# Graph network, first layer: accumulating transfers into four tables in place of a sort by source tile

## The chip, the core and the metric

One core of one Trainium2 chip runs the whole program. TensorE (PE) multiplies, VectorE (DVE), ScalarE (ACT) and GpSimd (POOL) work element by element, SyncE (SP) issues transfers. The metric is the device time of one execution in microseconds; less is better.

## The reference

`x` has 3125 nodes of 256 values, and there are 50,000 edges `src -> dst`, sorted by `dst`. Four layers follow one another, each with a layer norm and a ReLU ahead and a residual addition behind. Only the first is rewritten by the change:

```python
h = jnp.maximum(_layernorm(x, axis=-1), 0.0)
# rows = src, columns = dst
h = (h * norm0) @ weight
gathered = edge_vals[:, None] * h[dst]
rst = jax.ops.segment_sum(gathered, src, num_segments=N_NODES) + bias
x = x + jax.nn.relu(rst)
```

So each edge takes the row of its `dst` in `h`, times the edge's weight, and adds it to the row of its `src`. The second layer is two graph attentions (four heads, then one), the third keeps the 32 largest values of each row and takes means over edges into `dst`, the fourth is a four-head attention. These three sum by `dst`, in the order in which the edges are stored.

## The kernel before

Nodes are cut into NT = 25 tiles of 128 (NP = 3200 rows), edges into C = 392 chunks of 128, to which come 24 chunks for the tile borders that lie inside a chunk: CX = 416. Engines run their own lists of instructions and wait on semaphores; a block ends when all engines are through. The stages, in order of time:

- **Load** (L217 to L290). Edges, `x`, weights; a test of whether `dst` is sorted; statistics of the norm.
- **Preparation** (one block, L466). DVE turns edge numbers into floats, tile numbers, places of tile borders and masks of runs; PE transposes them in between; SP stores `dst_padded` and `low_rows` (the seven low bits of each number) to DRAM and reads back the first and last of each chunk (L513 to L518), which DVE awaits ahead of L594. Beside it the node table is computed for the first 13 of 25 tiles: ACT norms a tile, PE transposes it, ACT copies, PE multiplies by the weight, ACT copies twice, POOL splits each row into three bf16 parts, `parts0`. It has one PSUM bank each way.
- **Ranks** (second block, L642). A counting sort by the tile of `src` in four sublists: DVE makes 25 masks, PE counts them in 26 pieces, DVE scans (L724), POOL masks, DVE reduces (L716). The result is `rank_i`, the DRAM row to which each edge's row is sent. The other 12 tiles of the node table are made here.
- **Expansion and sums** (third block, L744; "units" of 8 chunks, 52 of them). SP loads the low bits, spread over the partitions; DVE turns them into masks of fp8 (L894, stored in DRAM as `one_hots` for the later layers) and of bf16 (`hot_e`, L899); PE multiplies the chunk's mask by the three parts of its `dst` tile (L1118), ACT scales by the edge weight (L864), and POOL scatters the 128 rows of the chunk, with the source number behind each (L907), to `sent` in DRAM (L872). Once a sublist of 104 chunks has landed, its 128 sorted steps are read back (`back`, L853), DVE compares source numbers with rows of the tile (`hot_a`, L1040), PE multiplies (L1125), and DVE adds to `x_sb` (L1051). A plan spreads the 384 steps of the first three sublists over the later units; the 128 of the last come behind the last unit. Last, L1074 does the ReLU and the residual addition.
- **Later layers.** `project` makes a layer's node table (L1219). In attention layers `look_up` finds each edge's logits: PE multiplies masks by the logit parts of 25 tiles (L1500), DVE masks by the tile (L1434), POOL folds the upper half of the tiles onto the lower (L1457), DVE reduces (L1426), while POOL gathers the first 72 chunks of rows. `aggregate_rows` sums by `dst`: POOL gathers the 128 rows of a chunk from DRAM (L1308) into a ring of 72 slots, ACT scales them per head (L1697), DVE makes the masks of four chunks in one instruction (L1714), PE multiplies (L1749), DVE adds (L1735). POOL gathers again into a slot when SP passes on that it is free (L1685).

## Time and profile before

| | |
|---|---|
| median of 3 runs | 3802.39 us (3802.2 to 3811.82) |
| the profiled execution | 3812.3 us, its span 3811.1 us |
| busy, share of the span | PE 61%, DVE 60%, POOL 58%, ACT 38% |
| mean granted TensorE clock | 0.759 |

How to read it: no engine is full over the span, since the stages have different limits; a stage is read from its own stretch, and within it from the waits. Busy time of a group of instructions is their union, the mean is that of one. "Idle before" is the time in which the engine stood still ahead of them, by what ended it; "issue" is time for which the profile shows no awaited event. A clock of 1.0 is 2.4 GHz, one of 0.5 is 1.2 GHz.

### The profile page before, as it was taken

Reading aid. Unit: us, or ns where it says so; the run is one execution under the profiler, and the core shown is the slowest. Engines: PE = TensorE matmul, PEld = TensorE weight load, DVE = VectorE, ACT = ScalarE, POOL = GpSimd, SP = SyncE. Lnnn points to the kernel's source line nnn. Section 1 sums busy time; section 2 is a strip of 40 time slices with the busy share of each in tenths; the row PEclk is TensorE's granted clock in tenths of the full one; section 3 lists DMA queues with packets and bytes.
Section 4 is the critical chain, followed back from the end, with each engine's and each line's share of the span. In section 5 each row is a group of like instructions: output and inputs, shape, how many; then the busy total and the mean of one; then the engine's idle time right before and its main releaser. Section 6 shows DMA issues by size and latency. Waiting matters only on the chain. (4 is left out here: it accounts for less than half of the span.)

```text
span 3811.1 us, 57338 instructions
## 1 busy us (share of the span) xinstructions
PE 2343.2 (61%) x11420; PEld 1401.3 (37%) x11420; DVE 2289.2 (60%) x5259; ACT 1431.6 (38%) x4779; POOL 2208.2 (58%) x2409
## 2 busy tenths in 40 slices
PE   4454666666766367773736777347777756367772
PEld 2233434444346333331624433123333346233331
DVE  4843555555767766656547655684444557766555
ACT  2232222222032199985334333220000032199883
POOL 2476554445008577773367777127777718577773
PEclk8676787778987599876659777566667777599876
DMA  2054665555625133332633333113333325133333
GB/s 49 14 163 160 184 182 173 178 172 170 184 88 168 50 96 103 101 103 77 201 98 103 102 103 102 51 53 104 101 104 104 103 84 159 44 102 102 101 104 103
DMA packets 285048, 432.96 MB, mean 114 GB/s; under 512 B 56485, under 2 KB 221284, under 8 KB 284772
## 3 DMA queue, kind: packets, MB, share of 16 engines
q0 software_dynamic: 95232, 261.03, 22.2%
q1 hardware_dynamic: 161768, 146.25, 13.6%
q10 hardware_dynamic: 27772, 22.75, 1.9%
q8 instruction: 82, 1.34, 0.1%
q14 instruction: 194, 1.59, 0.1%
HBM read 345.00 MB, written 84.83 MB: 113 GB/s over the span
## 5 line engine op out<-in xcount | busy, mean ns | idle before, releaser
L1308 POOL DMA_INDIRECT ring<-table,gidx_d x1568 | 1533.9, 978 | 856.6 <-POOLq L1150 371.3
L1749 PE MATMUL ps<-ring,hot 128*128 x3328 | 1297.4, 511 | 548.1 <-ACT ring L1697 217.3
L1735 DVE TENSOR_TENSOR acc<-acc,ps 128x265 f32 (+2 forms) x1664 | 710.4, 427 | 704.4 <-PE ps L1749 622.9
L1749 PEld LDWEIGHTS ps<-ring,hot 128*128 128x128 f32 x3328 | 671.4, 234 | 1173.7 <-issue 1117.4
L1697 ACT ACTIVATE ring<-ring,edge_aux 128x64 f32<-128x64 f32 (+1 forms) x3528 | 965.0, 355 | 297.0 <-DMA ring<-table,gidx_d 289.4
L872 POOL DMA_INDIRECT sent<-rows,rank_i x416 | 419.7, 1009 | 353.6 <-ACT rows L864 275.9
L1125 PE MATMUL ps_a<-back,hot_a 128*128 128x256 f32 x1024 | 388.9, 475 | 255.1 <-DVE hot_a L1040 250.4
L864 ACT ACTIVATE rows<-ps_e,w_x 128x256 f32<-128x256 f32 x416 | 194.5, 474 | 588.8 <-PE ps_e L1118 575.1
L1051 DVE TENSOR_TENSOR x_sb<-x_sb,ps_a 128x256 f32 x512 | 215.9, 422 | 174.9 <-PE ps_a L1125 162.5
L1125 PEld LDWEIGHTS ps_a<-back,hot_a 128*128 128x128 f32 x1024 | 186.6, 226 | 361.7 <-DVE hot_a L1040 351.1
L1714 DVE TENSOR_TENSOR hot<-iota,local_d 128x512 f32<-128x512 f32 x416 | 286.1, 688 | 15.3 <-issue 15.3
L1259 ACT ACTIVATE dev<-var 128x25 f32<-128x25 f32 x3 | 0.7, 226 | 730.7 <-DVE var L154 730.7
L1500 PE MATMUL ps_s<-parts,hot_s 128*128 128x100 bf16 (+1 forms) x3528 | 212.6, 224 | 82.1 <-DVE picked L1434 79.0
L1118 PE MATMUL ps_e<-parts,hot_e 128*128 x1176 | 233.6, 332 | 28.9 <-DVE hot_e L899 16.0
L1500 PEld LDWEIGHTS ps_s<-parts,hot_s 128*128 128x128 fp8e4 x3528 | 186.8, 114 | 90.2 <-issue 89.7
L1434 DVE TENSOR_TENSOR picked<-ps_s,hot_hi 128x400 f32<-128x400 f32 (+1 forms) x245 | 186.2, 783 | 36.0 <-PE ps_s L1500 25.5
L1040 DVE TENSOR_SCALAR hot_a<-iota,step_f,back 128x128 f32<-128x128 f32 x512 | 185.1, 368 | 14.4 <-DMA back<-sent 13.7
L1118 PEld LDWEIGHTS ps_e<-parts,hot_e 128*128 128x128 bf16 x1176 | 139.5, 119 | 134.2 <-issue 78.0
L1219 PE MATMUL prod<-W_sb,f_t 128*128 128x264 f32 (+2 forms) x400 | 132.3, 457 | 0.0
L907 DVE COPY rows<-src_x 128x8 f32<-128x8 f32 x52 | 9.2, 179 | 198.1 <-DMA sent<-rows,rank_i 198.1
L1426 DVE TENSOR_REDUCE at_src<-picked 128x208 f32 (+1 forms) x245 | 87.6, 360 | 65.8 <-POOL picked L1457 61.9
L1457 POOL TENSOR_TENSOR picked<-picked 128x192 f32<-128x192 f32 x196 | 104.3, 545 | 34.6 <-DVE picked L1434 31.8
(301 smaller groups left out, 1733.2 us busy)
## 6 DMA issues: line engine op xcount, KB each, us to landing
back<-sent SPq DMA_DIRECT2D x512, 130.0 KB, 2.5
ring<-table,gidx_d POOLq DMA_INDIRECT x1568, 2.8
hot_s<-one_hots SPq DMA_DIRECT2D x147, 128.0 KB, 2.5
hot_d<-one_hots ACTq DMA_DIRECT2D x147, 128.0 KB, 2.7
low<-low_rows SPq DMA_DIRECT2D x98, 128.0 KB, 4.2
one_hots<-hot SPq DMA_DIRECT2D x98, 128.0 KB, 3.8
sent<-rows,rank_i POOLq DMA_INDIRECT x416, 3.6
table<-h_sb SPq DMA_DIRECT2D x10, 640.0 KB, 3.3
```

The lines of the kernel that those rows point to most:

```text
L864: act.activation(rows[:, i % S, 0:F], ps_e[i % 3][:, 0:F], ACT.Copy, scale=w_x[:, i:i + 1]).then_inc(row_made, 1)
L872: pool.indirect_dma_start(out=sent, out_offset=bass.IndirectOffsetOnAxis(ap=rank_i[:, i:i + 1], axis=0), in_=rows[:, i % S, :], in_offset= ...
L1051: dve.tensor_tensor(x_sb[:, bass.ds(t, 1), :], x_sb[:, bass.ds(t, 1), :], ps_a[j % 3][:, 0:F].unsqueeze(1), ALU.add).then_inc(added, 1)
L1118: last = nc.tensor.matmul(ps_e[i % 3][:, 0:F], hot_of, of, start=(k == 0), stop=(k == 2))
L1125: nc.tensor.matmul(ps_a[j % 3][:, 0:F], hot_a[:, j % HOT, :], back[:, j % SA, 0:F], start=True, stop=True).then_inc(product, 1)
L1308: pool.indirect_dma_start(out=ring[:, c % SLOTS, 0:F], out_offset=None, in_=table, in_offset=bass.IndirectOffsetOnAxis(ap=gidx_d[:, c:c + ...
L1434: dve.tensor_tensor(picked[:, at, :, :, :].rearrange("p c h t -> p c t h"), ps_s[n % BANKS][:, 0:G * W].rearrange("p (c t h) -> p c t h", ...
L1500: last = nc.tensor.matmul(ps_s[at][:, g * W:(g + 1) * W], hot_s[:, r, (j * G + g) * P:(j * G + g + 1) * P].bitcast(fp8), parts[:, k, :, :] ...
L1697: last = act.activation(ring[:, s, h * ch:(h + 1) * ch], ring[:, s, h * ch:(h + 1) * ch], ACT.Copy, scale=aux[:, c, h:h + 1])
L1714: dve.tensor_tensor(hot[:, b % 2, :, :], iota[:, :].unsqueeze(1).broadcast_to([P, STEP_C, P]), local_d[:, STEP_C * b:STEP_C * (b + 1)].uns ...
L1735: dve.tensor_tensor(acc[:, bass.ds(t, 1), 0:W], acc[:, bass.ds(t, 1), 0:W], ps[n % B][:, 0:W].unsqueeze(1), ALU.add).then_inc(added, 1)
L1749: nc.tensor.matmul(ps[n % B][:, 0:W], hot[:, b % 2, n % STEP_C, :], ring[:, bass.ds(slots[n % B], 1), 0:W].rearrange("p o w -> p (o w)"), ...
```

## The change

First layer. The sort is gone: no `rank_i`, no `sent`, no sums by tile, no `parts0`. In its place stand four DRAM tables `sums` of NP + 128 rows. SP fills them in the load block, the first with the bias and the others with zeros, from two SBUF rows repeated (13.6 MB in all). The node table stays in SBUF as fp32, `table0`, and all 25 tiles of it are made in the preparation block, with two PSUM banks each way.

For each chunk, DVE makes three matrices of 128 x 128: `hot_w` (the edge's row in its `dst` tile, times its weight), `same` (which edges of the chunk have the same source; `src_b` holds the chunk's source numbers in every partition, read from DRAM 1024 at a time) and, from `same` and a lower triangle, the count of earlier edges with the same source (`found`). PE multiplies `hot_w` by `same` into `mix`, which sums the edges of one source; ACT copies it; PE multiplies `mix` by the tile of `table0`; ACT copies the 128 rows. POOL issues one indirect transfer with an addition to the chunk's table, chunk i to table i mod 4: the rows go to their source's row, a repeated source's to a spare row behind the table. Before transfer i POOL waits until that of i - 4, into the same table, has landed. The ring of rows in SBUF has 8 places in place of 16. Behind the block, a new one waits for the last landings, reads all four tables (13.1 MB), adds them in four parts, and does the ReLU and the residual addition.

Look-up, all attention layers: the folding on POOL is gone; DVE's reduction reads 25 tiles in place of 13, one piece behind the masking in place of three.

Aggregation, all four: the masks of four chunks are made with four instructions of 128 columns in place of one of 512.

The diff, cut to its core (renamed temporaries, the shifted plan of the list-making `extras` and the removed helpers left out):

```diff
-    KS = 4
-    SC = CX // KS
-    SJ = SC + NT - 1
-    J = KS * SJ
-    WM = F + 4
-    PIECES = 26
-    PW = KS * NT * SC // PIECES
...
+    SUMS = 4
...
-    S = 2 * GROUP
+    S = GROUP
...
-    sent = nc.dram_tensor("sent", (CX * P, WM), fp32, kind="Internal").ap()
+    src_padded = nc.dram_tensor("src_padded", (EP,), fp32, kind="Internal").ap()
+    sums = [nc.dram_tensor(f"sums_{n}", (NP + P, F), fp32, kind="Internal").ap() for n in range(SUMS)]
...
+                    sp.dma_start(start_row[:, :], row_broadcast(a["L0_gnn_bias"])).then_inc(start_in, 16)
+                    sp.wait_ge(loaded, 20 * 16)
+                    sp.wait_ge(start_in, 16)
+                    for n in range(SUMS):
+                        first = (start_row if n == 0 else zero_row)[:, :].unsqueeze(1).broadcast_to([P, NT + 1, F])
+                        sp.dma_start(sums[n].rearrange("(t p) f -> p t f", p=P), first).then_inc(sums_set, 16)
...
-                    table_act(act, 0, T1, ps_t, ps_h, table)
+                    for t in range(NT + 2):
+                        if t < NT:
+                            if t >= 4:
+                                act.wait_ge(turned_x, t - 3)
+                            act.activation(normed[:, t % 4, :], x_sb[:, t, :], ACT.Relu, bias=shift[:, t:t + 1], scale=rstd[:, t:t + 1]).then_inc(norm_made, 1)
+                        if 1 <= t <= NT:
+                            u = t - 1
+                            act.wait_ge(turned_x, u + 1)
+                            if u >= 2:
+                                act.wait_ge(product, u - 1)
+                            act.activation(f_t[:, u % 2, :], ps_t[u % 2][:, 0:F], ACT.Copy).then_inc(f_ready, 1)
+                        if t >= 2:
+                            u = t - 2
+                            act.wait_ge(product, u + 1)
+                            act.activation(table0[:, u, :], ps_h[u % 2][:, 0:F], ACT.Copy, scale=norm[:, u:u + 1]).then_inc(taken, 1)
...
+                    sp.dma_start(src_padded.rearrange("(b q p) -> q b p", b=QB, p=P),
+                                 rows_f[:, 0, :].rearrange("q (b p) -> q b p", p=P)).then_inc(stored, 16)
...
+                    tiles(0, 7)
...
+                    tiles(15, NT)
...
-            with ExitStack() as st, nc.Block() as block:
-                ps = banks(st, "place", 4)
...
+                    def load_src(q):
+                        if q >= 3:
+                            sp.wait_ge(same_made, GROUP * (q - 2))
+                        sp.dma_start(src_b[:, q % 3, :], row_broadcast(src_pieces[q, :])).then_inc(src_in[q % 3], 16)
...
+                    for i in range(CX + 1):
+                        if i < CX:
+                            act.wait_ge(mixed, i + 1)
+                            if i >= 3:
+                                act.wait_ge(expanded, i - 2)
+                            act.activation(mix[:, i % 3, :], ps_m[i % 2][:, 0:P], ACT.Copy).then_inc(mix_put, 1)
+                        if i >= 1:
+                            k = i - 1
+                            act.wait_ge(expanded, k + 1)
+                            if k >= S:
+                                act.wait_ge(row_out[k % S], 16 * (k // S))
+                            act.activation(rows[:, k % S, :], ps_e[k % 3][:, 0:F], ACT.Copy).then_inc(row_made, 1)
...
+                    pool.wait_ge(sums_set, 16 * SUMS)
                     for i in range(CX):
                         if i % GROUP == 0:
-                            pool.wait_ge(src_put, i // GROUP + 1)
+                            pool.wait_ge(addressed, i // GROUP + 1)
+                        if i >= SUMS:
+                            pool.wait_ge(row_out[(i - SUMS) % S], 16 * ((i - SUMS) // S + 1))
                         pool.wait_ge(row_made, i + 1)
-                        pool.indirect_dma_start(out=sent, out_offset=bass.IndirectOffsetOnAxis(ap=rank_i[:, i:i + 1], axis=0),
-                                                in_=rows[:, i % S, :], in_offset=None).then_inc(row_out[i % S], 16)
+                        pool.indirect_dma_start(out=sums[i % SUMS], out_offset=bass.IndirectOffsetOnAxis(ap=to_row[:, i:i + 1], axis=0),
+                                                in_=rows[:, i % S, :], in_offset=None, compute_op=ALU.add).then_inc(row_out[i % S], 16)
...
+                        if i < C and i % GROUP == 0:
+                            q = i // GROUP
+                            dve.wait_ge(src_in[q % 3], 16 * (q // 3 + 1))
+                        if i >= HELD:
+                            dve.wait_ge(mixed, i - HELD + 1)
+                        dve.tensor_scalar(hot_w[:, i % HELD, :], iota[:, :], local_x[:, i:i + 1], w_x[:, i:i + 1], ALU.is_equal, ALU.mult)
+                        if i >= 4:
+                            dve.wait_ge(sv, counted[i - 4])
+                        v.step(dve.scalar_tensor_tensor(earlier[:, i % 4, :], sources(i), src_x[:, i:i + 1], lower[:, :], ALU.is_equal, ALU.mult,
+                                                        accum_out=found[:, i:i + 1]))
+                        counted.append(v.n)
+                        dve.tensor_scalar(same[:, i % HELD, :], sources(i), src_x[:, i:i + 1], None, ALU.is_equal).then_inc(same_made, 1)
...
+                        v.link(dve.tensor_scalar(repeat[:, 0, :], found[:, of], 1.0, None, ALU.min))
+                        v.link(dve.tensor_tensor(repeat[:, 1, :], repeat[:, 0, :], spare[:, of], ALU.mult))
+                        dve.tensor_tensor(to_row[:, of], repeat[:, 1, :], src_x[:, of], ALU.add).then_inc(addressed, 1)
...
+                    for q in range(UNITS):
+                        for i in range(q * GROUP, (q + 1) * GROUP):
+                            same_source(i)
+                        addresses(q)
...
+                    def blend(i):
+                        pe.wait_ge(same_made, i + 1)
+                        if i >= 2:
+                            pe.wait_ge(mix_put, i - 1)
+                        nc.tensor.matmul(ps_m[i % 2][:, 0:P], hot_w[:, i % HELD, :], same[:, i % HELD, :], start=True, stop=True).then_inc(mixed, 1)
...
+                        pe.wait_ge(mix_put, i + 1)
...
+                        of = table0[:, bass.ds(tile, 1), :].rearrange("p o f -> p (o f)") if i < C else table0[:, tile, :]
+                        nc.tensor.matmul(ps_e[i % 3][:, 0:F], mix[:, i % 3, :], of, start=True, stop=True).then_inc(expanded, 1)
...
+            S_PARTS = (0, 7, 14, 20, NT)
+            terms = sb(st, "terms", [P, SUMS, NT, F], fp32)
+            terms_in = [sem(st, f"terms_in{g}") for g in range(len(S_PARTS) - 1)]
+            sv = sem(st, "dve_chain")
+
+            @block.sync
+            def _(sp):
+                for r in range(S):
+                    sp.wait_ge(row_out[r], 16 * len(range(r, CX, S)))
+                for g, (t0, t1) in enumerate(zip(S_PARTS, S_PARTS[1:])):
+                    for n in range(SUMS):
+                        sp.dma_start(terms[:, n, t0:t1, :], sums[n][t0 * P:t1 * P, :].rearrange("(t p) f -> p t f", p=P)).then_inc(terms_in[g], 16)
+
+            @block.vector
+            def _(dve):
+                v = Chain(dve, sv)
+                for g, (t0, t1) in enumerate(zip(S_PARTS, S_PARTS[1:])):
+                    dve.wait_ge(terms_in[g], 16 * SUMS)
+                    for n in (0, 2):
+                        v.step(dve.tensor_tensor(terms[:, n, t0:t1, :], terms[:, n, t0:t1, :], terms[:, n + 1, t0:t1, :], ALU.add))
+                    dve.wait_ge(sv, v.n)
+                    v.link(dve.tensor_tensor(terms[:, 0, t0:t1, :], terms[:, 0, t0:t1, :], terms[:, 2, t0:t1, :], ALU.add))
+                    v.step(dve.scalar_tensor_tensor(x_sb[:, t0:t1, :], terms[:, 0, t0:t1, :], 0.0, x_sb[:, t0:t1, :], ALU.max, ALU.add))
+                dve.wait_ge(sv, v.n)
...
-            folds = nh > 1
-            left = NT - NT // 2 if folds else NT
-            lag = 3 if folds else 1
+            lag = 1
...
-                        if folds:
-                            dve.wait_ge(folded, k + 1)
-                        else:
-                            dve.wait_ge(masked, RING + k + 1)
-                        dve.tensor_reduce(at_src[:, bass.ds(k * G, G), 0:nh], picked[:, at, :, :, 0:left], X, ALU.add).then_inc(src_summed, 1)
+                        dve.wait_ge(masked, RING + k + 1)
+                        dve.tensor_reduce(at_src[:, bass.ds(k * G, G), 0:nh], picked[:, at, :, :, :], X, ALU.add).then_inc(src_summed, 1)
...
-                    n_folds = PN * per_piece if folds else 0
                     for c in range(SLOTS):
                         gather(pool, ring, table, c)
-                        for k in range(c * n_folds // SLOTS, (c + 1) * n_folds // SLOTS):
-                            of = picked[:, k % RING, :, :, :]
-                            pool.wait_ge(masked, RING + k + 1)
-                            pool.tensor_tensor(of[:, :, :, 0:NT - left], of[:, :, :, 0:NT - left], of[:, :, :, left:NT], ALU.add).then_inc(folded, 1)
...
-                        dve.tensor_tensor(hot[:, b % 2, :, :], iota[:, :].unsqueeze(1).broadcast_to([P, STEP_C, P]),
-                                          local_d[:, STEP_C * b:STEP_C * (b + 1)].unsqueeze(2).broadcast_to([P, STEP_C, P]),
-                                          ALU.is_equal).then_inc(hot_made, 1)
+                        for i in range(STEP_C):
+                            n = STEP_C * b + i
+                            dve.tensor_scalar(hot[:, b % 2, i, :], iota[:, :], local_d[:, n:n + 1], None, ALU.is_equal).then_inc(hot_made, 1)
```

## Rows read from the trace of the kernel before

**Rows 1.** The windows view; us, busy us (instructions) per engine, PEclk, DMA share, GB/s.

```profile
98.00:183.00 85.00, 37.35 (x124) 19.70 (x124) 77.84 (x111) 19.45 (x48) 45.53 (x66) 0.66 0.00 0
183.00:345.00 162.00, 78.28 (x380) 50.39 (x381) 65.80 (x132) 50.81 (x113) 115.73 (x113) 0.69 0.50 163
345.00:950.00 605.00, 390.12 (x1657) 248.76 (x1655) 342.08 (x903) 143.71 (x303) 303.55 (x303) 0.79 0.58 175
950.00:1074.00 124.00, 93.95 (x276) 42.37 (x276) 90.82 (x276) 0.00 (x0) 0.43 (x1) 0.93 0.62 173
1074.00:1082.00 8.00, 0.00 (x0) 0.00 (x0) 7.43 (x3) 0.00 (x0) 0.00 (x0) 0.67 0.00 0
```

**Rows 2.** The groups view of 0 to 1100 us; columns as on the page, part 5.

```profile
L1051 DVE TENSOR_TENSOR x_sb<-x_sb,ps_a 128x256 f32 x512 | 215.9, 422 | 174.9 <-PE ps_a L1125 162.5 <-issue 3.2 <-DVE x_sb L1051 0.4
...
L1040 DVE TENSOR_SCALAR hot_a<-iota,step_f,back 128x128 f32<-128x128 f32 x512 | 185.1, 368 | 14.4 <-DMA back<-sent 13.7 <-issue 0.3
...
L907 DVE COPY rows<-src_x 128x8 f32<-128x8 f32 x52 | 9.2, 179 | 198.1 <-DMA sent<-rows,rank_i 198.1
...
L1074 DVE SCALAR_TENSOR_TENSOR x_sb<-x_sb,parts 128x6400 f32<-128x6400 f32 x1 | 6.8, 6826 | 0.0
```

**Rows 3.** The single-line view of the gathers, L1308, from 2600 to 3050 us.

```profile
L1308 POOL DMA_INDIRECT ring<-table,gidx_d x352: 945/949/1467, 2600.2 to 3049.4; - x176
...
  issue: 79.9, 262
...
DMA to landing us min/median/max: 2.7/2.8/3.9
```

**Rows 4.** The windows view, as in Rows 1, of the later layers.

```profile
1141.00:1272.00 131.00, 90.87 (x1578) 87.01 (x1574) 98.07 (x185) 30.12 (x98) 112.30 (x158) 0.72 0.53 158
1336.00:1750.00 414.00, 299.31 (x821) 152.38 (x822) 252.46 (x610) 382.25 (x1547) 314.77 (x318) 0.89 0.35 101
1830.00:1850.00 20.00, 20.00 (x111) 17.06 (x110) 7.79 (x19) 8.05 (x36) 0.00 (x0) 1.00 0.32 109
2600.00:3050.00 450.00, 341.55 (x750) 169.12 (x748) 217.03 (x469) 0.00 (x0) 342.85 (x352) 0.70 0.35 103
```

**Rows 5.** The DMA view of 3750 to 3790 us: issues, KB, us to landing.

```profile
ring<-table SPq DMA_DIRECT2D x1, 1920.0 KB, 11.7
ring<-table SPq DMA_DIRECT2D x1, 1280.0 KB, 6.6
```

**Rows 6.** The timeline of the preparation: start us, us, what.

```profile
45.56 0.91 SPq L513 DMA_DIRECT2D chunk_first<-dst_padded  x1
...
53.83 4.14 SPq L518 DMA_DIRECT2D next_first<-dst_padded  x4
...
73.93 0.17 DVE L594 TENSOR_TENSOR last_rows<-rows_f,next_first 98x4 f32<-98x4 f32 x1
```

**Rows 7.** The single-line view of the scatters, L872, over the whole span.

```profile
L872 POOL DMA_INDIRECT sent<-rows,rank_i x416: 968/974/4352, 191.0 to 949.5; - x139
...
  issue: 77.7, 247
...
DMA to landing us min/median/max: 2.4/3.6/8.0
```

**Rows 8.** The groups view of the four-head look-up, 1141 to 1272 us.

```profile
L1434 DVE TENSOR_TENSOR picked<-ps_s,hot_hi 128x400 f32<-128x400 f32 x94 | 76.8, 846 | 8.1 <-PE ps_s L1500 6.7 <-DVE at_src L1426 1.3
...
L1426 DVE TENSOR_REDUCE at_src<-picked 128x208 f32 x91 | 32.8, 361 | 29.6 <-POOL picked L1457 28.1
```

**Rows 9.** The page, part 5.

```profile
L1714 DVE TENSOR_TENSOR hot<-iota,local_d 128x512 f32<-128x512 f32 x416 | 286.1, 688 | 15.3 <-issue 15.3
```

**Rows 10.** The DMA view of 1336 to 1750 us: POOL's queue (packets, MB, share).

```profile
q0 software_dynamic: 15216, 41.57, 34.4%
```

**Rows 11.** The DMA view of 183 to 345 us: SP's queue.

```profile
q1 hardware_dynamic: 12240, 11.17, 24.7%
```

More of the change, by code:

```diff
@@ L612, in tiles @@
                             if t == 0:
-                                table_pe(pe, 0, 0, ps_t, ps_h, table)
-                            product_pe(pe, t, 0, ps_t, ps_h, table)
-                            if t + 1 < T1:
-                                table_pe(pe, t + 1, 0, ps_t, ps_h, table)
+                                turn(0)
+                            if t + 1 < NT:
+                                turn(t + 1)
+                            pe.wait_ge(f_ready, t + 1)
+                            if t >= 2:
+                                pe.wait_ge(taken, t - 1)
+                            for k in range(K2):
+                                last = nc.tensor.matmul(ps_h[t % 2][:, 0:F], f_t[:, t % 2, k * P:(k + 1) * P], W_sb[:, k, 0:F],
+                                                        start=(k == 0), stop=(k == K2 - 1))
+                            last.then_inc(product, 1)
                     pe.wait_ge(cast, 2)
@@ L878, in _ @@
                     requests = [0]
+                    counted = []
+                    NB = NT - 1
                     def ask():
@@ L1080, in answer @@
                     def answer(q):
[L1081 removed]
+                        if not 1 <= q <= 17:
                             return
```

526 lines of the change are left out of this document (135 added, 391 removed).

## Prediction

> **What bounds the kernel now.** I read the busy time by stretch first, then the costliest groups, then single lines. The first layer ends at 1081 us. The reader should see three parts in it, behind a preparation that ends at 98 [rows 1]. From 98 to 183 DVE is busy for 77.84 of 85 us: the sort positions are worked out, and no edge row moves. From 183 to 950 no engine is full: POOL is busy for 116 of 162 us and then 304 of 605, DVE 342 of 605, PE 390 of 605 at a granted clock of 0.79. These are 416 chunks in 767 us, 1.84 us each, and the cause is a ring of waits: DVE waits 198.1 us in all for scatters to land before it writes the next source numbers (L907), and the bookkeeping for 512 sums shares DVE and PE with the expansion [rows 2]. From 950 to 1074 only the sums are left, 138 of them at 0.9 us, with DVE busy for 90.82 us of 124.
>
> Behind the first layer, the three attention aggregations and the one of the graph layer follow POOL: in 450 us of the latter it issues 352 gathers, each 0.95 us of busy time, with 0.30 us of "issue" behind it (79.9 us over 262), so 1.25 to 1.28 us per chunk [rows 3]. DVE has 217 of 450 us of work there and 252 of 414 in a four-head layer, PE 342 and 299 [rows 4]. What DVE or PE gain or lose in these stretches is hidden up to that pitch.
>
> **Part 1, what goes.** The stretch 98 to 183 (85 us), the tail 950 to 1074 (124 us), the last pass of 6.83 us, and in the middle the 512 reads, masks (0.368 us each) and additions (0.422 us) of the sorted rows [rows 1, 2].
>
> **Part 2, the preparation, 98 becomes 110.** SP now writes four tables of 3.4 MB, 13.6 MB, from about 21 us on. The nearest bulk transfer carries two pieces of 3.2 MB together in 11.7 us, 0.28 MB per us [rows 5], so 49 us: it ends near 70. SP's stores and its twelve small reads come behind it on the same queue. Their issue took from 45.56 to 57.97 us before, and DVE wanted them at 73.93 [rows 6]. Now they come at about 70 + 3 + 12.4 + 2 = 87 us, 13 us late. Behind that wait stand DVE's run masks, and behind these PE's transposes and the last ten of 25 tiles. Tiles now have two banks each way and one scaled copy less, and PE alone can do them quickly, so they don't add. I take +12 us; bounds 0 (the write hidden) and +32 (it runs at half that rate).
>
> **Part 3, the accumulating stage: the pitch of a chunk decides.** The candidates, one by one:
>
> POOL: one indirect transfer for each of 416 chunks as before. Scatters take 0.974 us plus 0.31 (77.7 over 247) [rows 7], 1.29 us: the floor, if an accumulating one costs POOL no more. No row shows one; if a third descriptor per row cost its share, the busy part would be half longer, 1.77 us in all.
>
> DVE: three operations of 128 columns a chunk, at most 0.368 us each as L1040, 1.10 us; two masks of 0.755 for each eight chunks, 0.19; three small operations at 0.18 for each eight, 0.07; sum 1.36. Successive DVE instructions overlap: in the tail 138 pairs of 0.368 + 0.422 = 0.79 us show 0.66 us of busy time [rows 1, 2], 16% less, hence 1.14. DVE lies at 1.14 to 1.36 us.
>
> PE: two fp32 products, of 128 and of 256 columns. Where PE never idles, at full clock, 111 records of products of 256 columns and of transposes fill 20.00 us [rows 4], 0.18 us each; an fp32 product has two records. A chunk is four records, 0.72 us at clock 1.0 and 1.44 us at 0.5. PE binds only if the clock stays at its lower level.
>
> ACT: a copy of at most 0.45 us (50.81 over 113) [rows 1] and one of half the width, 0.7 to 0.9 us. Not the bound.
>
> Landing: this is the new wait. POOL waits before transfer i for the landing of i - 4, since both write one table. Behind it stand POOL's later transfers, then ACT (ring of eight), then PE and DVE. So the pitch is at least (landing + about 0.3 us to the next issue) / 4. Plain scatters land in 2.4 / 3.6 / 8.0 us (least, median, most) [rows 7], gathers from DRAM in 2.8 [rows 3]. An accumulating transfer has to read its target and then write it. In sequence, with the 0.97 us of issue counted once: 3.6 + 2.8 - 1.0 = 5.4 us, pitch 1.43. Below: 3.6 us, and POOL's 1.29 binds. Above: 8.0 us, 2.08. I take 1.5, near the sequence, since the queues are fuller than where 3.6 was measured.
>
> Sum in the profiled execution: 110 + 13 (before: stage at 183, first scatter at 191; now eight chunks of DVE stand ahead of it) + 416 x 1.5 = 624 + 6 for the last landing = 753 us. Then the four tables are read back, 13.1 MB at 0.28 MB per us, 47 us, and the last part's four passes cost 4 x 6.83 / 5 = 6 us [rows 1, 5]. End 806 instead of 1081: **-275 us**. Each 0.1 us of pitch is 42 us.
>
> **Part 4, look-up without the folding.** In a four-head layer this takes 131 us for 98 pieces [rows 4]. DVE's reduction of 208 columns takes 361 ns after 28.1 us of waits for POOL [rows 8]. With 400 columns it costs at most 192 ns more at the rate of 6,826 ns for 6,400 columns [rows 2], rounded to 0.2: +19.6 us against -28.1, two layers, **-17 us**. Bounds: -56 (reduction hidden), +39 (waits replaced by PE's).
>
> **Part 5, four masks instead of one instruction.** 104 times 0.688 us [rows 9] become 4 x 0.22 to 4 x 0.368 us: up to 0.79 us more per group of four, 82 us of DVE work per layer. DVE per chunk rises from 252 / 416 = 0.61 to at most 0.81 us, under POOL's 1.25, so it is hidden. Visible is only the start of each of four layers, two groups before the first product: **+5 us**; bounds 0 and +20. Without the cover it would be 330 us.
>
> -275 - 17 + 5 = -287. The profiled execution took 3812.3 us, 10 more than the median 3802.39; the difference is put on the median: **3515 us**.
>
> **What the Trainium skill says against it.** The trace shows 0.344 x 414 / 318 = 0.45 us of each DMA engine for one gather of 128 KB [rows 4, 10], and 11.17 MB of SP's transfers in 24.7% of 162 us, 0.28 MB per us [rows 11]. The stage moves 131 KB per chunk on SP (source numbers, low bytes, masks), 0.47 us. With a plain price the engines have 0.92 us of work a chunk; with a double one 1.37, still under 1.5 but nearly full. The Trainium skill, in Collectives: The Full Stack (The bandwidth ceiling), says that an addition in a DMA needs two source reads where a copy needs one, and ran at about half the rate of a copy. By that rule the double price is the right one. No row here shows it; the landing time would suffer from the queues, which is part of the second rival.
>
> **Rivals.** (A) *Landing in the middle*, 6.7 to 8.5 us: pitch 1.75 to 2.19, centre 1.95, +187 us, 3702 us. For it: plain scatters already reach 8.0 us. Against: their median is 3.6.
> (B) *Accumulation slower than the old sums*: from a landing of 8.5 us (pitch (8.5 + 0.3) / 4 = 2.19) the gain of 287 us is gone; place: POOL's wait for i - 4. With the engines near full and a double price, landing 10 us gives a pitch of 2.58, 416 x 1.08 = +449, **3964 us**. For it: two reads and a write in place of two moves, unknown descriptor work, engine load. Against: all parts as measured add to 5.4 us.
> (C) *POOL's floor*: landing under 4.9 us, pitch 1.29, -87 us, 3428 us. DVE's upper bound of 1.36 speaks against.
> (D) *DVE locks POOL out*. On record, 512 masks of L1040 ran beside the scatters, whose median is 974 ns with a least of 968 [rows 2, 7]: no lengthening. If DVE's three operations of 128 columns (1.10 us, less 16%, 0.93) did add to POOL's 1.29, the pitch would be 2.22, +300 us, 3815 us. The row speaks against it, so 2 in 100. The Trainium skill, in SBUF — State Buffer (Two separate sides), says that DVE in its two-port modes locks GpSimd out while GpSimd writes the descriptors of POOL's transfers; the trace of the sorted scatters does not bear this out for masks like L1040.
>
> **Chances.** Forecast (pitch 1.4 to 1.75, 3473 to 3620) with C (3420 to 3473): 0.50, of it 0.12 for C. A: 0.18. B: 0.30. D: 0.02. About no change, a pitch at 2.16 to 2.22, takes 0.01 each from A, B and D. A measurement of this kernel can tell 0.3% (11 us) from none. Faster 0.50 + 0.17 = 0.67, same 0.03, slower 0.29 + 0.01 = 0.30. For 8 in 10 the range has to go well into B: 3410 to 4000; the likeliest case's own range is 3420 to 3620.
>
> **What would show it.** Right: no PE or DVE work like the rank stretch, first-layer end near 806 us, accumulating transfers 1.4 to 1.6 us apart, landing 5 to 6 us, POOL idle on a DMA. Part 2: SP's small reads near 87 us. Part 4: look-up at 122 us. Part 5: aggregations still at 1.25 to 1.28 us a chunk. Wrong: landing above 8.5 us, or POOL busy above 1.5 us for one, or PE busy throughout at clock 0.5.

## The result and the profile after

The changed kernel takes 3616.82 us (median of 4 runs, 3614.25 to 3618.51) against 3807.11 us before (4 runs, 3802.2 to 3816.57): a ratio of 0.9497, 95% interval 0.9474 to 0.9519, 190 us less. The forecast was 287 us less, 3515 us. The profiled execution has a span of 3615.1 us, against 3811.1 before.

The windows view of the changed kernel, columns as in [rows 1]: preparation, the accumulating stage in three parts, reading back, then the first four-head look-up and the aggregation behind it.

```profile
20.00:62.00 42.00, 2.11 (x14) 2.01 (x15) 16.99 (x64) 2.60 (x4) 3.98 (x8) 1.00 1.00 330
62.00:105.00 43.00, 37.67 (x184) 28.78 (x182) 26.37 (x96) 29.04 (x73) 0.00 (x0) 0.96 0.09 9
...
105.00:200.00 95.00, 60.69 (x217) 46.62 (x217) 69.23 (x296) 28.06 (x98) 70.23 (x43) 0.75 0.79 157
200.00:700.00 500.00, 296.14 (x1076) 238.60 (x1076) 284.23 (x1234) 150.13 (x514) 412.19 (x258) 0.72 0.80 137
700.00:900.00 200.00, 121.75 (x418) 94.44 (x419) 103.36 (x461) 60.23 (x210) 164.14 (x103) 0.75 0.73 108
...
922.00:977.00 55.00, 0.00 (x0) 0.00 (x0) 28.84 (x16) 0.00 (x0) 0.20 (x1) 0.50 0.77 241
...
1037.00:1148.00 111.00, 82.10 (x1560) 75.40 (x1558) 109.95 (x192) 29.39 (x96) 59.58 (x63) 0.88 0.61 184
1231.00:1640.00 409.00, 277.55 (x784) 141.25 (x782) 266.32 (x890) 366.74 (x1490) 294.02 (x304) 0.88 0.37 107
```

The bookkeeping stretch of 85 us and the tail of 124 us from [rows 1] are gone. What is new is in the last of the engines' five columns, POOL: 412.19 of 500 us, where it was half idle in the middle of the old stage (303.55 of 605 us) [rows 1]. Each of the other engines has 40% of these 500 us or more to spare. The line that makes this, from the single-line view of the accumulating transfer (compare [rows 7]):

```profile
L731 POOL DMA_INDIRECT sums<-rows,to_row x416: 1552/1558/2121, 116.8 to 920.6; - x139
its engine sat idle before it (us, times) until:
  issue: 87.2, 286
  ACT rows L720: 76.3, 53
  DMA sums<-rows,to_row: 31.7, 68
...
DMA to landing us min/median/max: 3.7/4.4/8.7
```

An accumulating transfer keeps POOL busy for 1.558 us (median), a plain one for 0.974 [rows 7]. With the 0.30 us of "issue" (87.2 over 286) the floor is 1.86 us a chunk. The stage runs at (920.6 - 116.8) / 415 = 1.94 us from one transfer to the next (the pitch), so POOL explains all but 0.08 of it. The landing, which the forecast took for the bound, is waited for only 68 times, 31.7 us in all. ACT's copy into the ring of rows waits for landed transfers (`ACT rows L720` is held for 460.3 us by them), but that is the queue of a producer behind a slower consumer.

The DMA view of 200 to 700 us, POOL's queue and SP's (packets, MB, share of 16 engines):

```profile
q0 software_dynamic: 37216, 33.90, 56.0%
q1 hardware_dynamic: 23169, 34.01, 23.9%
```

The later layers gained as well. The aggregations' gathers have a mean of 950 ns; before it was 978 (1533.9 us for 1568 of them):

```profile
L1129 POOL DMA_INDIRECT ring<-table,gidx_d x1568 | 1489.3, 950 | 803.6 <-issue 355.8
```

**Where the 190 us are**, by the two profiled executions. The first layer ends at 977 us instead of 1081: 104. The look-ups of the two four-head layers take 110.5 us each instead of 134: 47. The four aggregations take 9 to 12 us less each: about 41. These make 192 of the 196 us between the two spans.

### The profile page after: what moved, and what is told of

Its sections match the earlier page's. It is cut to its first block and busy times, and to the rows that moved or that the text cites. A ratio compares the mean times of both kernels' runs of the same rounds, so it can differ in the third digit from the quotient of the medians.

```text
span 3615.1 us, 54435 instructions
## 1 busy us (share of the span) xinstructions
PE 2157.6 (60%) x10781; PEld 1384.2 (38%) x10781; DVE 2285.4 (63%) x7090; ACT 1461.7 (40%) x5170; POOL 2237.6 (62%) x2112
## 5 line engine op out<-in xcount | busy, mean ns | idle before, releaser
L731 POOL DMA_INDIRECT sums<-rows,to_row x416 | 665.3, 1599 | 197.9 <-issue 87.2
L922 PE MATMUL ps_e<-table,mix 128*128 (+1 forms) x832 | 377.3, 547 | 313.3 <-ACT mix L714 312.4
L1526 DVE TENSOR_SCALAR hot<-iota,local_d 128x128 f32<-128x128 f32 x1664 | 375.2, 304 | 15.0 <-issue 15.0
L720 ACT ACTIVATE rows<-ps_e 128x256 f32<-128x256 f32 x416 | 159.8, 384 | 552.4 <-DMA sums<-rows,to_row 460.3
L768 DVE TENSOR_SCALAR hot_w<-iota,local_x,w_x 128x128 f32<-128x128 f32 x416 | 158.8, 382 | 333.7 <-PE ps_m L915 312.3
L922 PEld LDWEIGHTS ps_e<-table,mix 128*128 128x128 f32 x832 | 176.5, 263 | 360.5 <-issue 337.7
L915 PEld LDWEIGHTS ps_m<-same,hot_w 128*128 128x128 f32 x832 | 217.8, 264 | 57.6 <-DVE same L774 8.2
L915 PE MATMUL ps_m<-same,hot_w 128*128 128x128 f32 x832 | 211.1, 346 | 7.0 <-DVE same L774 6.9
L771 DVE SCALAR_TENSOR_TENSOR earlier<-src_b,src_x,lower 128x128 f32<-128x128 f32 x392 | 135.8, 346 | 0.0
L774 DVE TENSOR_SCALAR same<-src_b,src_x 128x128 f32<-128x128 f32 x392 | 126.4, 323 | 0.0
```

The lines of the kernel that those rows point to most:

```text
L720: act.activation(rows[:, k % S, :], ps_e[k % 3][:, 0:F], ACT.Copy).then_inc(row_made, 1)
L731: pool.indirect_dma_start(out=sums[i % SUMS], out_offset=bass.IndirectOffsetOnAxis(ap=to_row[:, i:i + 1], axis=0), in_=rows[:, i % S, :], ...
L768: dve.tensor_scalar(hot_w[:, i % HELD, :], iota[:, :], local_x[:, i:i + 1], w_x[:, i:i + 1], ALU.is_equal, ALU.mult)
L915: nc.tensor.matmul(ps_m[i % 2][:, 0:P], hot_w[:, i % HELD, :], same[:, i % HELD, :], start=True, stop=True).then_inc(mixed, 1)
L922: nc.tensor.matmul(ps_e[i % 3][:, 0:F], mix[:, i % 3, :], of, start=True, stop=True).then_inc(expanded, 1)
L1526: dve.tensor_scalar(hot[:, b % 2, i, :], iota[:, :], local_d[:, n:n + 1], None, ALU.is_equal).then_inc(hot_made, 1)
```

## The experiments

Twelve kernels were run. All ratios are against the kernel before on the same chip; its median differed by up to 9 us from chip to chip, so a difference in us between two changed kernels is good to about that.

**What POOL's instruction costs, and what the landing does.** Five kernels change only the first layer.

Without the addition:

```diff
-  in_=rows[:, i % S, :], in_offset=None, compute_op=ALU.add).then_inc(row_out[i % S], 16)
+  in_=rows[:, i % S, :], in_offset=None).then_inc(row_out[i % S], 16)
```

> The changed kernel whose 416 transfers of the first layer overwrite their rows instead of adding to them (compute_op left out; the addition is what it leaves out). Theory A (POOL's own price of an accumulating transfer, 1.56 us against 0.97 for a plain one, sets the pitch of 1.94 us): the DMA instruction falls to about 0.97 us, the pitch to 1.27 to 1.45 us (POOL 0.97 + 0.30, or DVE's 1.14 to 1.36), the stage is 200 to 270 us shorter, about 3350 to 3420 us. Rival B (the landing of the transfer before in the same table sets it, 4.9 us + 0.3 over 4 tables = 1.3, and POOL's instruction is long only because it waits for room in its queue): the instruction stays above 1.3 us where the transfers write as many bytes.

Measured: 3414.93 us, ratio 0.8947 (0.8934 to 0.8961). The single-line view of this kernel:

```profile
L731 POOL DMA_INDIRECT sums<-rows,to_row x416: 965/971/1525, 119.9 to 711.1; - x139
...
DMA to landing us min/median/max: 2.4/3.8/7.1
```

The instruction is back at 0.971 us, the pitch at 1.42 us, and the kernel is 202 us faster than the changed one. Theory A holds. The forecast's pitch of 1.5 us lies close to this kernel's, whose transfers cost POOL nothing extra. It doesn't run at POOL's 1.28 either: POOL also waits for landings (47.6 us) and for ACT's rows (94.4 us). The DMA view of 200 to 700 us shows the second half of the price:

```profile
q0 software_dynamic: 16976, 46.38, 24.7%
```

That is 16976 / 352 = 48 packets and 500 x 0.247 / 352 = 0.35 us of each DMA engine per transfer. The accumulating one has 37216 / 258 = 144 packets and 500 x 0.560 / 258 = 1.09 us: three times both, for the same 128 rows of 1 KB.

Half of each row (the tables, their clearing and their reading back have half the width too; of the edit only the transfer is shown):

```diff
-  in_=rows[:, i % S, :], in_offset=None, compute_op=ALU.add)
+  in_=rows[:, i % S, 0:F // 2], in_offset=None, compute_op=ALU.add)
```

> The changed kernel that adds only the first 128 of 256 columns of each row (128 rows of 512 bytes instead of 1024; the other half of the first layer's sum is left out). Theory A (POOL's price is per row described, not per byte): the instruction stays at 1.55 us and the pitch at 1.86 us, and only clearing and reading back get shorter, 20 to 35 us: 3580 to 3600 us. Rival B (the price follows the bytes or the queue's drain, q0 takes 55.8% of the DMA engines' time in the stage): the instruction falls below 1.3 us, and the pitch to 1.4 to 1.6, 3450 to 3520 us.

Measured: 3585.63 us, ratio 0.9394 (0.938 to 0.9409).

```profile
L731 POOL DMA_INDIRECT sums<-rows,to_row x416: 1552/1559/2082, 111.7 to 902.9; - x139
...
DMA to landing us min/median/max: 3.2/3.4/8.0
```

The price of POOL's instruction is the same to a nanosecond, with half the bytes and a landing of 3.4 us. The pitch is 1.91. The kernel is 31 us faster and its first layer ends 36 us earlier; what takes back 5 later isn't known. Of the 36 us, 5 lie before the first transfer, 13 between the first and the last (with 3.0 us of waits for landings instead of 31.7) and 18 in reading back. Theory A holds again in that the price doesn't follow the bytes; whether it follows the rows is the next question.

Half of the rows:

```diff
-  ap=to_row[:, i:i + 1] ... in_=rows[:, i % S, :]
+  ap=to_row[0:P // 2, i:i + 1] ... in_=rows[0:P // 2, i % S, :]
```

> The changed kernel whose transfers add only the rows of the first 64 partitions, 64 rows of 1024 bytes each (the other 64 rows of each chunk are left out). With half the bytes per row the instruction kept its 1.56 us. Theory R (POOL pays per row): the instruction falls to between 0.8 and 1.15 us and the pitch to 1.3 to 1.5, 3400 to 3450 us. Theory C (a fixed price of the accumulating form, 0.59 us above a plain transfer whatever the rows): with half of a plain transfer's rows saved at most, the instruction stays at 1.2 us or more.

Measured: 3550.39 us, ratio 0.931 (0.9294 to 0.9325).

```profile
L731 POOL DMA_INDIRECT sums<-rows,to_row x416: 1404/1410/1936, 119.6 to 855.4; - x139
```

64 rows less save 0.148 us, 2.3 ns a row. If each row costs the same, 128 rows account for 0.3 of 1.56 us and the rest is fixed per instruction. Theory C holds. Fewer transfers would then pay and smaller ones hardly; fewer were not tried. Packets do follow the rows (22492 / 282 = 80, 64 less than 144).

Two tables instead of four:

```diff
-    SUMS = 4
+    SUMS = 2
```

> The changed kernel with two tables instead of four, so that a transfer waits for the one two before it. If the landing (4.4 to 4.9 us) stays what it is, each table takes a transfer every 4.9 + 0.3 us, a pitch of 2.6 us: 0.66 us more on 416 chunks, plus 275 us, less 20 to 30 us for half the tables' clearing and reading back: 3850 to 3880 us, above the kernel before. Rival: with half as many transfers under way each lands sooner (3.2 us, as the plain ones of the kernel before, gives a pitch of 1.75, below POOL's 1.86): same time or 20 us faster, 3590 to 3620 us.

Measured: 3772.74 us, ratio 0.9886 (0.987 to 0.9901), 156 us slower than the changed kernel: between the forecast of the experiment and its rival.

```profile
L731 POOL DMA_INDIRECT sums<-rows,to_row x416: 1547/1557/2092, 104.4 to 1093.8; - x139
its engine sat idle before it (us, times) until:
  DMA sums<-rows,to_row: 265.9, 318
...
DMA to landing us min/median/max: 3.6/3.8/8.3
```

Now the landing binds: POOL waits 318 times for the transfer two before. The pitch is 2.38 us, so a table takes one each 4.77 us, although the median landing is 3.8: the long ones count (the mean is 4.4). The mechanism that the forecast took for the bound exists, and the four tables had pushed it under POOL's floor. Half as many tables also start the stage 12 us earlier.

Three tables, with nine buffers of rows:

```diff
-    SUMS = 4
-    S = GROUP
+    SUMS = 3
+    S = 9
```

> The changed kernel with three tables, 9 buffers of rows. With two tables the pitch was 2.38 us, so a transfer and its landing took 4.77 us; over three tables that is 1.59 us, below POOL's own 1.56 + 0.30 = 1.86. Expected: pitch stays between 1.90 and 1.97 us, the start of the stage comes up to 6 us earlier (two tables: 12 us) and reading back is some 10 us shorter: 3595 to 3610 us. Rival: landings of up to 8.7 us, which four tables forgive, are waited for with three: pitch 2.0 to 2.1 us, 3630 to 3680 us.

Measured: 3664.12 us, ratio 0.9613 (0.9597 to 0.9628). I missed it, and the rival came true.

```profile
L731 POOL DMA_INDIRECT sums<-rows,to_row x416: 1549/1558/2081, 110.0 to 977.7; - x139
its engine sat idle before it (us, times) until:
  DMA sums<-rows,to_row: 118.0, 128
...
DMA to landing us min/median/max: 3.7/3.9/8.1
```

The mean said that three tables suffice (4.77 / 3 = 1.59, under 1.86). But the mean over a table is not what POOL waits for: each late landing stalls it, 128 times for 0.92 us on average. Pitch 2.09, 47 us slower than with four.

The traces show when the late ones come. Once per eight chunks SP issues five transfers in a row, the last of them the load of the next 1024 source numbers into all partitions (`src_b`, 512 KB, 6.2 us to landing here). The timeline of this kernel:

```profile
501.73 0.43 SPq L687 DMA_DIRECT2D src_b<-src_padded  x1
502.24 1.56 POOL L731 DMA_INDIRECT sums<-rows,to_row  x1 [0.30 <-issue]
504.10 1.56 POOL L731 DMA_INDIRECT sums<-rows,to_row  x1 [0.31 <-issue]
507.99 1.56 POOL L731 DMA_INDIRECT sums<-rows,to_row  x1 [2.33 <-DMA sums<-rows,to_row]
509.85 1.56 POOL L731 DMA_INDIRECT sums<-rows,to_row  x1 [0.30 <-issue]
```

With two tables, 139 transfers were under way beside such a load and landed in 5.8 us (median), 8.3 at most; the other 277 in 3.8, 4.4 at most. With three tables it is 6.1 and 8.1 us for 166 transfers, 3.8 and 5.0 for 204 (46 have no recorded landing). Of POOL's 128 waits here, 112 fall between 3 us before such a load and its landing (111.2 of 118.0 us). So the late landings belong to SP's loads. No run changes these loads, and which of the five transfers does it isn't separated.

**The two small parts.** The fold of the look-up, taken out of the kernel before:

```diff
-  pool.tensor_tensor(of[:, :, :, 0:NT - left], of[:, :, :, 0:NT - left], of[:, :, :, left:NT], ALU.add)...
-  dve.tensor_reduce(at_src[...], picked[:, at, :, :, 0:left], X, ALU.add)
+  dve.tensor_reduce(at_src[...], picked[:, at, :, :, :], X, ALU.add)
```

> The kernel before with the fold on POOL taken out of the two four-head look-ups, the reduction reading all 25 sums. Theory Q (the two look-ups went from 134 to 110.5 us each in the changed kernel, and nothing but this part touches them): minus 47 us, 3760 us (ratio 0.988), each look-up about 110 us. Rival: the prediction's own value, minus 17 us, 122 us per look-up (ratio 0.9955), and the rest of the gain comes from what else changed.

Measured: 3770.15 us, ratio 0.9879 (0.9864 to 0.9894), 45 us less. Its windows view, first look-up:

```profile
1142.00:1253.00 111.00, 80.72 (x1544) 73.68 (x1540) 109.98 (x192) 28.05 (x92) 58.35 (x62) 0.88 0.61 180
```

DVE is busy for 109.98 of 111 us, where it was for 98.07 of 131 [rows 4]; over its whole look-up, before:

```profile
1142.00:1277.00 135.00, 89.87 (x1560) 86.01 (x1557) 101.89 (x192) 29.37 (x96) 116.76 (x165) 0.73 0.52 155
```

The two look-ups take 112.6 and 111.3 us from their first reduction to their last, as in the changed kernel (111.4 and 111.9; before 134.8 and 135.1). Theory Q holds: the whole gain of the look-ups belongs to this part. In the first look-up of the changed kernel (the groups view of 1037 to 1148 us):

```profile
L1249 DVE TENSOR_TENSOR picked<-ps_s,hot_hi 128x400 f32<-128x400 f32 x97 | 81.9, 855 | 6.7 <-PE ps_s L1310 6.6
L1241 DVE TENSOR_REDUCE at_src<-picked 128x400 f32 x95 | 52.8, 562 | 0.0
```

The reduction costs 0.20 us more than the 361 ns of [rows 8], as reckoned, but the wait is gone whole, and successive DVE instructions overlap: 81.9 and 52.8 us fit into 109.95.

The masks, in the kernel before:

```diff
-  dve.tensor_tensor(hot[:, b % 2, :, :], iota..., local_d..., ALU.is_equal).then_inc(hot_made, 1)
+  for i in range(STEP_C):
+      n = STEP_C * b + i
+      dve.tensor_scalar(hot[:, b % 2, i, :], iota[:, :], local_d[:, n:n + 1], None, ALU.is_equal).then_inc(hot_made, 1)
```

> The kernel before with one part of the change: the mask of four chunks (TENSOR_TENSOR with two SBUF inputs, 688 ns) becomes four TENSOR_SCALAR masks of one chunk. Theory P (the old mask holds up POOL's gathers while it runs: mean 990 ns per gather against a median of 949 in the kernel before, 951 against 946 in the changed one): the gathers' mean falls to about 951 ns, the four aggregations lose 9 to 12 us each, 41 in all, the time falls to about 3765 us (ratio 0.989). Rival H (the prediction's Part 5: 400 extra DVE instructions, hidden): plus 0 to 5 us, gathers stay at 990 ns, ratio 1.000 to 1.001, and the changed kernel's shorter aggregations come from something else.

Measured: 3778.25 us, ratio 0.9901 (0.9885 to 0.9916), 37 us less. Theory P holds: the gathers' mean is 950 ns. The same four masks of one chunk, but as TENSOR_TENSOR:

```diff
-  dve.tensor_scalar(hot[:, b % 2, i, :], iota[:, :], local_d[:, n:n + 1], None, ALU.is_equal)
+  dve.tensor_tensor(hot[:, b % 2, i, :], iota[:, :], local_d[:, n:n + 1].broadcast_to([P, P]), ALU.is_equal)
```

> The kernel before with the mask of four chunks cut into four TENSOR_TENSOR of one chunk each: as many instructions as in the changed kernel, but each still with two SBUF inputs. Theory P1 (it is the form with two SBUF inputs that holds POOL up, for as long as it runs): gathers' mean stays at 980 ns or more, time within 0.3% of before (3795 to 3820 us). Theory P2 (it is the length of the single instruction that holds POOL up, short ones fit between): gathers' mean about 951 ns and 3765 us, as with the TENSOR_SCALAR masks.

Measured: 3785.44 us, ratio 0.9919 (0.9906 to 0.9933). The gathers in the groups view of POOL, first with TENSOR_SCALAR, then with TENSOR_TENSOR:

```profile
L1308 POOL DMA_INDIRECT ring<-table,gidx_d x1568 | 1489.6, 950 | 859.2 <-POOLq L1150 372.3 <-issue 329.1 <-SPq L1685 155.9
```

```profile
L1308 POOL DMA_INDIRECT ring<-table,gidx_d x1568 | 1501.5, 958 | 859.5 <-POOLq L1150 372.4 <-issue 329.7 <-SPq L1685 155.3
```

and the timeline of the kernel before in its first aggregation (start us, us, what):

```profile
1504.04 0.69 DVE L1714 TENSOR_TENSOR hot<-iota,local_d 128x512 f32<-128x512 f32 x1
1504.34 1.21 POOL L1308 DMA_INDIRECT ring<-table,gidx_d  x1 [0.30 <-issue]
...
1509.69 0.95 POOL L1308 DMA_INDIRECT ring<-table,gidx_d  x1 [0.30 <-issue]
...
1510.84 0.68 DVE L1714 TENSOR_TENSOR hot<-iota,local_d 128x512 f32<-128x512 f32 x1
1510.95 1.40 POOL L1308 DMA_INDIRECT ring<-table,gidx_d  x1 [0.30 <-issue]
```

The two gathers that begin while the long mask runs take 1.21 and 1.40 us, one beside nothing of the kind 0.95. Both end 0.82 or 0.83 us after the mask's end, and this is the rule in the whole aggregation: 45 of its 320 gathers begin 0.04 to 0.54 us after a mask's start, and each ends 0.82 us after that mask's end, whatever its own start. Every other gather, also one that begins before the mask or within 0.03 us of its start, takes 0.94 to 0.96 us (save one of 1.01 beside DVE's clearing of the sums). So POOL waits for the end of the mask that came first. The 45 gathers lose 13 us together, and with cut masks this aggregation is 12 us shorter (438.6 instead of 450.5). Cutting the mask in four takes most of the hold-up away, whether the pieces have one or two SBUF inputs: P1 fell, P2 holds for the larger part. The longest gather in this aggregation is then 1.03 us with TENSOR_SCALAR and 1.08 with TENSOR_TENSOR, so both forms still hold POOL up, each for one short piece. The remaining 8 ns a gather and 7 us (the two intervals overlap) may be the share of the second input; that is not shown. The Trainium skill, in SBUF — State Buffer (Who interferes with whom), says that a DVE instruction with two SBUF inputs contends with a GpSimd instruction that reads SBUF, and infers that a TENSOR_TENSOR doesn't stall the writing of descriptors. The trace agrees with the first: one of 0.69 us held gathers up by as much as 0.52 us (1467 ns beside 949). It can't tell whether the inference fails, since a gather also reads its row numbers (`gidx_d`) from SBUF.

The first layer alone, with both small parts undone in the changed kernel:

> The changed kernel with the fold and the masks of four chunks put back: the change of the first layer alone. Theory: the first layer alone gives 104 us, the two small parts 89 us and they simply add: about 3703 to 3707 us (ratio 0.973), first layer over at about 977 us as in the changed kernel. Rival: the first layer's new form also changes what the later stages cost (their gathers, their clock), so that the time lies over 15 us away from that.

Measured: 3721.13 us, ratio 0.975 (0.9736 to 0.9763), 94 us less than before, where 104 were expected. In absolute time it lies 14 to 18 us above the expected 3703 to 3707, of which 8 are the kernel before on this chip (3815.3 instead of 3807.1). The three parts add to 94 + 45 + 37 = 176 us against 190 measured together. The changed kernel's interval is 9 us to either side and each part's is 5 to 6, so these 14 us are about what the noise can make; that the parts simply add is not refuted, and not shown closer than that. The first layer runs as in the changed kernel (first transfer 117.1, last 918.8).

**Does DVE hold up the accumulating transfers too?** Their mean is 1599 ns against a median of 1558. Two suspects: the mask of earlier rows (two SBUF inputs, 0.35 us, one per chunk), and the one-hot of 1024 columns (one SBUF input, 0.76 us, two for every eight chunks). The first:

```diff
-  src_x[:, i:i + 1], lower[:, :], ALU.is_equal, ALU.mult,
+  src_x[:, i:i + 1], ps_l[:, 0:P], ALU.is_equal, ALU.mult,
```

> The changed kernel with the triangle of earlier rows read from a free PSUM bank, so that the mask of earlier rows (SCALAR_TENSOR_TENSOR, 0.35 us, one per chunk) has one SBUF input instead of two. Theory P (two SBUF inputs hold POOL up: mean 1599 ns against a median of 1558 for the accumulating transfer): the mean falls to about 1560 ns, 0.04 x 416 = 16 us off the first layer where POOL sets the pitch, 3600 us (ratio to the changed kernel 0.9955). Rival: POOL's own spread has another cause, no change (3612 to 3620 us).

Measured: 3624.19 us, ratio 0.9494 (0.9481 to 0.9507): no change. From 200 to 700 us the transfer's mean is 1595 ns, in the changed kernel 1598. This theory fell. The second:

```diff
-  dve.tensor_scalar(hot8[:, r, :], low[:, r, :], part[:, 0:1], ...)
+  for k in range(4):
+      of = slice(k * PIECE // 4, (k + 1) * PIECE // 4)
+      last = dve.tensor_scalar(hot8[:, r, of], low[:, r, of], part[:, 0:1], ...)
```

> The changed kernel with DVE's one-hot of 1024 columns (one SBUF input, 0.76 us, two every eight chunks) cut into four of 256 columns; the same rows are computed. Theory L (a long instruction of DVE holds up the transfer that POOL is issuing, short ones let it through, as the aggregations' masks did when they were cut): the accumulating transfer's mean falls from 1599 to below 1575 ns, 10 to 17 us off the stage, 3600 to 3608 us. Rival (as reading the triangle from PSUM did nothing, the 41 ns between mean and median have another cause): 3612 to 3622 us, or 5 to 10 us more where DVE's extra 0.25 us per one-hot counts.

Measured: 3608.36 us, ratio 0.9463 (0.9448 to 0.9478).

```profile
L731 POOL DMA_INDIRECT sums<-rows,to_row x416 | 655.2, 1575 | 195.0 <-issue 95.6 <-ACT rows L720 76.0 <-DMA sums<-rows,to_row 22.8
```

In this group line of the whole span the mean is 1575 ns, 10 us less busy time, and the longest transfer takes 1.81 us instead of 2.12. Of the 27 transfers that took 1.8 us or more in the changed kernel, one is left. Theory L holds, at the edge of its numbers: the long instruction is the one that POOL waits out, as in the aggregations, and here with a single SBUF input. The time is 8 us lower, with the two ratios' intervals overlapping a little at their ends (0.9474 to 0.9478), so a gain is likely and not shown. It has the lowest time of the versions that compute the whole result.

Both ideas for a faster version in one, three tables with twelve buffers and the cut one-hot:

> Three tables with 12 buffers of rows and the one-hot of 1024 columns cut in four, as a version that should beat the changed kernel: start of the stage up to 6 us earlier, 10 us less reading back, and 0 to 15 us for shorter transfers: 3580 to 3605 us; if landings are waited for with three tables, 3620 to 3670.

Measured: 3672.59 us, ratio 0.9629 (0.9614 to 0.9645). I missed this one too: it is no faster than three tables alone (0.9613), and the case named second came true. The landings are waited for here too (100.0 us over 65 waits); twelve buffers of rows don't remove the wait, since it is for the table.

## Why the prediction was off by 102 us in a range that held

**Step by step.** *What goes* and *what bounds the later layers* were right: both stretches vanished, and the aggregations still follow POOL, 294.02 us busy in 409.

*Part 2, preparation.* Forecast 110 us for 98, first transfer at 123. The stage's first load comes at 105.4 and the first transfer at 116.8: 6 us better. The timeline of SP in the changed kernel, and DVE's first instruction of the preparation in each kernel (changed, before):

```profile
21.02 25.32 SPq L250 DMA_DIRECT2D sums<-zero_row  x3
60.05 0.40 SPq L476 DMA_DIRECT2D dst_padded<-rows_f  x1
...
65.13 0.92 SPq L489 DMA_DIRECT2D chunk_first<-dst_padded  x1
...
73.27 4.14 SPq L494 DMA_DIRECT2D next_first<-dst_padded  x4
```

```profile
55.02 0.06 DVE L500 MEMSET next_first<- 98x4 f32 x1 [22.15 <-PEq L302]
37.48 0.06 DVE L524 MEMSET next_first<- 98x4 f32 x1 [4.67 <-PEq L292]
```

SP was held up, and its small reads end at 77 us against 87 forecast. But it was not the reads alone that came late: the load block ends only when SP has issued the last of the four tables (46.3 us), and so the whole preparation starts 17.5 us later, which the forecast hadn't seen. It then needs 50 us to the stage's first load, where 60 led to the end of the old one. That the stage began close to the forecast is in part luck. The clearing ran at 330 GB/s from 20 to 62 us, not at the 0.28 MB per us that I took from another stage.

*Part 3, the pitch: the step that failed.* The price of POOL's instruction. The forecast wrote 1.29 us as its floor "if an accumulating one costs POOL no more", named 1.77 as the other end, and then let the landing decide at 1.5. POOL's busy part rose by 0.58 us instead, 1.86 in all, above even the upper end, and the pitch came out at 1.94. That is (1.937 x 415) - 624 = 180 us. For an operation that no row showed, the lower end was built into the sum as if it were measured. With 1.77 us the forecast would have been 3627 us. The forecast's own signs say the same: "POOL busy above 1.5 us for one" stood there as a sign of being wrong, and it came true (1.558). The landing term, 5.4 us, was over-sized for most transfers: the median is 4.4 us, and 3.8 without a load of SP's beside them. That the time, 3617 us, still lies in the likeliest case's own range, 3420 to 3620, is luck: the pitch doesn't lie in its 1.4 to 1.75, and the gains of parts 4 and 5, 70 us more than forecast, brought the time to 3 us inside the edge. Reading back took 56 us from the last transfer against 59 forecast. Together: 806 - 6 + 180 - 3 = 977, as measured.

*Part 4.* Forecast -17 us, measured -45, inside its bounds of -56 to +39. The added work was right, the wait removed was taken from one group of rows (28.1 us), where DVE stood idle for 33 us (135 - 101.89), and 1 us is left of it; and the reduction of 400 columns overlaps its neighbours, so that DVE's busy time per look-up rose from 102 to 110 us, by 8 instead of 19.6. 33 - 1 - 8 is the 24 us that a look-up lost.

*Part 5.* Forecast +5 us, measured -37: the wrong sign, outside its bounds of 0 to +20. I read that DVE had room, which it had, and costed the edit by DVE's time alone. What the 688 ns mask of [rows 9] did to POOL stood in [rows 3]: a maximum of 1467 ns beside a median of 949.

Errors of 180 us one way and 28 + 42 + 6 + 3 = 79 the other leave 101 of the 102 us that the forecast was low. That this closes to 1 us is chance: the 45 and 37 us come from runs of their own, which with the first layer's alone add to 176 of 190 us, and 5 of the 102 us are the median before, 3807 us in the end instead of 3802.

**The rivals.** A (landing in the middle, pitch centre 1.95, 3702 us) gives the right pitch for a wrong reason: two tables show the wait it describes, four hardly do (31.7 us). B (slower than before, 3964 us) needed a landing of 8.5 us; the median is 4.4, and even two tables stay below the kernel before. C (POOL's floor, 3428 us) has the right engine with the wrong price; with a plain transfer the chip gives 3415. D (DVE locks POOL out, 3815 us) is refuted as it stood, for masks of 128 columns: with the three of them in each chunk the least and median transfer differ by 6 ns. But the mechanism exists for long DVE instructions, and the change removed some of it from four stages. The reading against it went by the median of 974 ns; a median doesn't see a few that are held up, and the mean of the same scatters was 1009 ns.

The rule from the Trainium skill that a transfer with an addition, which needs two source reads, runs at about half the rate of a copy (Collectives: The Full Stack, The bandwidth ceiling) points the right way and is too mild here: 1.09 us of each engine against 0.35 for the same rows without the addition. Both queues together fill the engines to 0.80.

## What to carry to other kernels

When a change brings an operation that the trace has never shown, price it from above on every engine that touches it, the issuing one first: here the instruction that starts the transfer, not the transfer, set the pace. Look at the gap between median and maximum of a paced instruction and at what ran beside the long ones; a single long DVE instruction under cover can cost the engine that does the pacing more than four short ones. And size a ring by its late arrivals, and look at what else is being moved when they come: three tables fit the cycle of 4.77 us and still stalled POOL 128 times, mostly beside SP's loads.

## What the runs showed of the hardware

- An indirect transfer with addition keeps POOL busy for 1.558 us for 128 rows of 1024 bytes, 1.559 for 128 of 512 bytes and 1.410 for 64 of 1024 bytes; without addition 0.971 for 128 of 1024 bytes.
- With addition each row adds a packet (144 for 128 rows, 80 for 64), without it there are 48 for 128 rows. Engine time per transfer: 1.09 us (1024-byte rows), 36.5% of 500 us over 264 = 0.69 us (512-byte rows), 0.35 us (1024-byte rows, no addition).
- Landing, median: 3.3 us (64 rows), 3.4 (half rows), 3.8 with two tables, 3.9 with three, 4.4 with four. That isn't more transfers under way: without a load of SP's beside them the median is 3.8 us with two, three and four tables, beside one 5.8, 6.1 and 5.6. With four tables more of the transfers meet a load (235 of 364 recorded, 139 of 416 with two).
- A DVE instruction of 0.69 us stretched gathers of 0.95 us to as much as 1.47 us: one that begins 0.04 to 0.54 us after it ends 0.82 us after its end. In four pieces of 0.3 us the mean gather came down from 978 to 950 or 958 ns.
